# Sinks and the value bias as rows of the compressed values, the residual finished in the attention loop, and the compressed probabilities transposed last

**Profiler page.** One profiled execution on the slowest core, in us unless ns is written; L12 is line 12 of the kernel. 1 busy time (PEld: TensorE's weight loads), 2 busy tenths in 40 slices (PEclk: granted clock), 3 DMA queues, 4 the chain that ended last, 5 costly groups with the idle time before them and its releaser, 6 DMA issues. The chain is left out here.

```text
span 1287.4 us, 24383 instructions
## 1 busy us (share of the span) xinstructions
PE 1170.2 (91%) x7501; PEld 1016.8 (79%) x7501; DVE 957.3 (74%) x2580; ACT 892.0 (69%) x3221; POOL 520.4 (40%) x424
## 2 busy tenths in 40 slices
PE   4979999999999999999999999997569997899990
PEld 3868888888888888888888888886358876789880
DVE  7467787878787887878787777783986557777773
ACT  3468999899989998998989898884223335444440
POOL 3123343434343433433333333330307753566661
PEclk8779999999999999999999999999699999899995
DMA  7062111111111111111101000000105548577778
GB/s 257 1 186 65 37 30 36 31 36 39 27 39 30 37 30 37 30 36 33 34 12 63 2 2 1 1 2 10 72 1 176 174 151 246 88 125 122 122 110 277
DMA packets 74031, 90.32 MB, mean 70 GB/s; under 512 B 14577, under 2 KB 66002, under 8 KB 73554
## 3 DMA queue, kind: packets, MB, share of 16 engines
q1 hardware_dynamic: 58738, 67.37, 17.2%
q0 software_dynamic: 14448, 19.31, 9.0%
q10 hardware_dynamic: 720, 2.10, 0.4%
HBM read 65.25 MB, written 40.66 MB: 82 GB/s over the span
## 5 line engine op out<-in xcount | busy, mean ns | idle before, releaser
L653 ACT ACTIVATE prob<-psum,nmx,rstd_q 128x256 f32<-128x256 f32 (+16 forms) x512 | 243.1, 521 | 0.0
L1122 POOL TENSOR_TENSOR prob<-prob,inv 128x512 f32<-128x512 f32 x64 | 86.8, 1356 | 288.1 <-DVE inv L860 288.1
L1126 POOL TENSOR_TENSOR rstd<-ms_eps,half_const 128x4 f32<-128x4 f32 x64 | 88.3, 1380 | 191.0 <-DVE ms_eps L818 191.0
L417 PE MATMUL psum<-w_split,h_now 128*128 128x512 f32 x384 | 159.6, 416 | 4.2 <-DVE h_now L919 4.2
L1628 POOL DMA_INDIRECT acc<-y_out,xs_t x79 | 123.7, 1566 | 86.6 <-DVE y_out L1880 58.2
L419 PE MATMUL psum<-w_split,h_now 128*128 128x512 f32 x384 | 153.9, 401 | 0.0
L418 PE MATMUL psum<-w_split,h_now 128*128 128x512 f32 x384 | 153.2, 399 | 0.0
L632 ACT ACTIVATE squares<-qk_tok 128x128 f32<-128x128 f32 x512 | 152.1, 304 | 0.7 <-DVE qk_tok L811 0.4
L477 PEld LDWEIGHTS psum<-probT,v_ring 128*128 128x128 f32 x1024 | 119.1, 191 | 16.2 <-ACT probT L675 16.2
L477 PE MATMUL psum<-probT,v_ring 128*128 128x128 f32 x1024 | 128.8, 279 | 0.1
L653 ACT ACTIVATION_READ_ACCUMULATOR prob<-psum,nmx,rstd_q 128x1 f32 x512 | 121.9, 238 | 0.0
(11 more groups left out here) (313 smaller groups left out, 3597.6 us busy)
## 6 DMA issues: line engine op xcount, KB each, us to landing
xs<-in_pads SPq DMA_DIRECT2D x45, 273.0 KB, 3.5
xs_t<-xs SPq DMA_DIRECT2D x79, 136.5 KB, 2.6
w_stage<-in_w_groups SPq DMA_DIRECT2D x48, 96.0 KB, 1.9
acc<-in_pads SPq DMA_DIRECT2D x2, 2176.0 KB, 14.8
w_ex<-in_w_ex SPq DMA_DIRECT2D x9, 480.0 KB, 9.3
stage<-in_w_ex SPq DMA_DIRECT2D x7, 608.0 KB, 4.8
sh_raw<-in_w_sh SPq DMA_DIRECT2D x1, 2304.0 KB, 8.3
x_acc<-in_x SPq DMA_DIRECT2D x2, 1024.0 KB, 7.1
```

The source lines that it names most:

```text
L417: t.matmul(out, lhs[1], rhs[0], start=start, stop=free, skip_group_check=free)
L653: ins = a.activation(prob[:, h, lo + to:hi + to], psum[:, SC_BANK + h, lo:hi], ACT.Exp, bias=nmx[:, c, h:h + 1], scale=rstd_q[:, h:h + 1], ...
L1122: g.tensor_tensor(prob[:, heads, at], prob[:, heads, at], bc(inv[:, 0, heads], 2, 2 * P), ALU.mult).then_inc(s["prob_ready"], 1)
L1126: g.tensor_tensor(rstd[:, 0, :], ms_eps[:, 0, :], half_const[:, 0:HG], ALU.pow).then_inc(s["rstd_ready"], 1)
```

**Timings so far.**

| what | value |
| --- | --- |
| median of 3 executions | 1288.84 us (1286.38 to 1289.68) |
| profiled execution, its time | 1289.22 us |
| profiled execution, its span | 1287.4 us |
| TensorE busy | 1170.2 us, 91% |
| VectorE busy | 957.3 us, 74% |
| ScalarE busy | 892.0 us, 69% |
| GpSimd busy | 520.4 us, 40% |

**Task.**

```python
# S = 2048 tokens, HID = 256, NH = 16 heads of HD = 128, C = S / 16 = 128 compressed entries
cs = einsum('bhsd,bcd->bhsc', q, ck) * scale              # against the compressed keys
cs = where(cmask, cs, -1e9)
sink_s = einsum('bhsd,hd->bhs', q, sink_k) * scale
attn = softmax(concatenate([cs, sink_s[..., None]], -1), -1)
ctx_c = einsum('bhsc,bcd->bhsd', attn[..., :C], cv) + attn[..., C:] * sink_v[None, :, None, :]
lv = (h @ Wlv + blv)                                      # local values, with a bias for each head
ctx_l = einsum('bhst,bhtd->bhsd', softmax(local scores), lv)
out = (0.5 * (ctx_c + ctx_l)) as (S, NH * HD) @ Wo + bo
x = x + ga * out
h = layernorm(x) * (1 + cb) + sb
x = x + gb * (top-4 of 16 routed experts of h + gated shared expert of h)
```

**Change tried.** The sinks' values and the value bias become 8 more rows of the compressed values (`cv_both` for paired tiles, `cv_sink` for the others but the last of a group). The weight of a sink is written by GpSimd on a diagonal of the probabilities (`place_sinks`), that of the bias is a diagonal of ones that VectorE sets once in a group. These rows need room, so tile 6 of each group is no longer paired. The last tile of a group has no free rows and keeps its sinks for the product behind the loop, which is now one transpose and one product for one tile. `bo` is gated and added to `x_acc` by GpSimd in 16 steps of the loop. The statistics of the second layernorm are taken in the last group's steps; the factor of its first half is ready before the loop ends. The compressed probabilities are transposed after the local ones, behind all four heads' scores, and their products come behind the local ones. The weights of the shared expert are loaded at the end of the loop, and GpSimd makes all their low parts, once the norm is through; before, VectorE made two of the six and GpSimd the others during the norm. Core of the diff:

```diff
-KC = P // 2 + P // R
+PAIR_ROW = P // 2 - 2 * P // R
+FULL_ROW = P - P // R
...
-        cv_both = put("cv_both", [P, HD], F32R)
+        cv_both = put("cv_both", [P, NG, HD], F32R)
+        cv_sink = put("cv_sink", [P, 2, NG, HD], F32R)
+        sink_rows = put("sink_rows", [P, 2, NG, HD])
+        cv_masked = put("cv_masked", [P, 2, HD])
...
-        t_order = (2, 0, 1)
+        t_order = (0, 1, 2)
...
-            return width(u) < P // 2
+            return width(u) <= PAIR_ROW
...
+        def own_rows(row):
+
+            return prob[:].rearrange("p h c -> p (h c)")[:, LC + row:LC + row + (HG - 1) * (LW + 1) + 1:LW + 1]
+
+        def sink_at(u):
+
+            return (PAIR_ROW, P // 2 + PAIR_ROW) if paired(u) else (FULL_ROW + HG,) if tile_of(u) < NT - 1 else ()
...
+                sp.wait_ge(s["h_split"], NU)
+                load(sh_raw[:], "w_sh", s["sh_early"])
...
                 def turn_probs(u, parts, nxt2=True):
-                    if parts[0] == 2:
-                        pe.wait_ge(s["ent_prob"], u + 1)
-                    else:
-                        pe.wait_ge(s["prob_ready"], u + 1)
-                        pe.wait_ge(s["prob_own"], u + 1)
-                    if nxt2 and parts[0] != 2:
+                    pe.wait_ge(s["prob_ready"], u + 1)
+                    pe.wait_ge(s["prob_own"], u + 1)
+                    if nxt2:
                         pe.wait_ge(s["qk_biased"], u + 3)
                     for c in parts:
-                        lo, n = (LC, rows_of(u)) if c == 2 else (c * P, P)
+                        if c == 2:
+                            pe.wait_ge(s["ent_prob"], u + 1)
+                            pe.wait_ge(s["sinks_placed"], sinks_to(u))
+                        lo, n = (LC if c == 2 else c * P), P
                         for h in range(HG):
                             ins = t.transpose(psum[0:n, t_banks[c], h * P:(h + 1) * P], prob[:, h, lo:lo + n], ident[:])
                         ins.then_inc(s["p_turned"], 1)
 
                 def context(u, nxt2=True):
+                    if u == 0:
+                        pe.wait_ge(s["cv_set"], 2)
                     pe.wait_ge(s["v_out"], u + 1)
-                    pe.wait_ge(s["p_ready"], 3 * u + 1)
                     if nxt2:
                         pe.wait_ge(s["v_out"], u + 3)
-                    n = rows_of(u)
-                    ent = [probT_ent[0:n, part, :, :].rearrange("p h t -> p (h t)") for part in range(2)]
+                    ent = [probT_ent[:, part, :, :].rearrange("p h t -> p (h t)") for part in range(2)]
                     if paired(u):
-                        cvs = [cv_both[:], None, cv_both[:]]
+                        cvs = [cv_both[:, group_of(u), :], None, cv_both[:, group_of(u), :]]
+                    elif tile_of(u) < NT - 1:
+                        cvs = [cv_sink[:, part, group_of(u), :] for part in (0, 1, 0)]
                     else:
-                        cvs = [cv_split[0:n, 0, :], cv_split[0:n, 1, :], cv_split[0:n, 0, :]]
-                    t.matmul(psum[:, V_BANK, :], cvs[0], ent[0], start=True, stop=True)
+                        cvs = [cv_split[:, part, :] for part in (0, 1, 0)]
+                    for c in range(2):
+                        pe.wait_ge(s["p_ready"], 3 * u + 1 + c)
+                        for h in range(HG):
+                            t.matmul(psum[:, V_BANK, h * P:(h + 1) * P], v_ring[:, slot_of_v(u, c), h * HD:(h + 1) * HD], probT[:, c, h, :],
+                                     start=(c == 0 and h == 0), stop=True, skip_group_check=True)
+                    pe.wait_ge(s["p_ready"], 3 * u + 3)
+                    t.matmul(psum[:, V_BANK, :], cvs[0], ent[0], start=False, stop=True, skip_group_check=True)
                     if not paired(u):
                         t.matmul(psum[:, V_BANK, :], cvs[1], ent[0], start=False, stop=True, skip_group_check=True)
-                    for c in range(2):
-                        pe.wait_ge(s["p_ready"], 3 * u + 2 + c)
-                        for h in range(HG):
-                            t.matmul(psum[:, V_BANK, h * P:(h + 1) * P], v_ring[:, slot_of_v(u, c), h * HD:(h + 1) * HD], probT[:, c, h, :],
-                                     start=False, stop=True, skip_group_check=True)
                     pe.wait_ge(s["p_low"], u + 1)
                     ins = t.matmul(psum[:, V_BANK, :], cvs[2], ent[1], start=False, stop=True, skip_group_check=True)
                     ins.then_inc(s["ctx_done"], 1)
...
-                    score(u, range(HG - 1))
+                    score(u, range(HG))
                     if prev:
-                        turn_probs(u - 1, t_order[:1], nxt)
-                    score(u, (HG - 1,))
-                    if prev:
-                        turn_probs(u - 1, t_order[1:], nxt)
+                        turn_probs(u - 1, t_order, nxt)
                         context(u - 1, nxt)
...
+                    if u == 0:
+                        high_rows()
                     exps(u)
+                def high_rows():
+
+                    act.wait_ge(s["sums_ready"], 2)
+                    a.copy(cv_both[:], sink_rows[:, 1, :, :]).then_inc(s["rows_high"], 1)
+                    a.copy(cv_sink[:, 0, :, :], sink_rows[:, 0, :, :]).then_inc(s["rows_high"], 1)
...
                     if tile_of(u) == 0:
-                        v.memset(ent[:, :, :, width(u):P // 2 - P // R], 0.0)
-                    if width(u) == P // 2:
-                        v.memset(prob[:, :, LC + width(u):LC + KC], 0.0)
+                        v.memset(prob[:, :, LC + width(u):LC + P // 2 - 1], 0.0)
+                        v.memset(prob[:, :, LC + P // 2 + width(u):LC + P], 0.0).then_inc(s["ones_set"], 1)
+                        dve.wait_ge(s["ones_set"], group_of(u) + 1)
+                        for row in (PAIR_ROW + HG, P // 2 + PAIR_ROW + HG, FULL_ROW):
+                            v.memset(own_rows(row), 1.0)
+                    if width(u) == PAIR_ROW + P // R:
+                        v.memset(prob[:, :, LC + width(u):LC + FULL_ROW], 0.0)
...
+                    if NT + NT // 2 <= u < 2 * NT + NT // 2:
+                        dve.wait_ge(s["bo_added"], u - NT - NT // 2 + 1)
                     v.tensor_tensor(x_acc[:, i, :], x_acc[:, i, :], psum[:, V_BANK, 0:HID], ALU.add).then_inc(s["acc_done"], 1)
+
+                def low_both():
+
+                    half = slice(P // 2, P)
+                    dve.wait_ge(s["rows_high"], 1)
+                    v.tensor_tensor(cv_both[half, :, :], sink_rows[half, 1, :, :], cv_both[half, :, :].bitcast(F32), ALU.subtract).then_inc(s["cv_set"], 1)
+
+                def keep_stats(u):
+
+                    dve.wait_ge(s["acc_done"], u + 1)
+                    i = tile_of(u)
+                    v.bn_stats(stats[:, i, :], x_acc[:, i, :]).then_inc(s["stats_kept"], 1)
+                    if i == NT // 2 - 1:
+                        dve.wait_ge(s["stats_kept"], NT // 2)
+                        moments(chain_on(dve, s["mom_step"]), 0).then_inc(s["var_kept"], 1)
...
+                    if prev and tile_of(u - 1) == NT - 1:
                         keep_sink(u - 1)
                     if nxt:
                         mean_square(u + 1, 0)
                         rotate_add(u + 1)
+                    if nxt2:
+                        low_h(u + 2)
                     if prev:
                         low_probs(u - 1)
-                    if nxt2:
-                        low_h(u + 2)
                     if outs:
                         low_out(u - 1)
...
+                def place_sinks(u):
+
+                    for row in sink_at(u):
+                        g.tensor_tensor(own_rows(row), prob[:, :, LC - 1 + shift(u)], inv[:, 1, :], ALU.mult).then_inc(s["sinks_placed"], 1)
...
+                        place_sinks(u - 1)
                     if nxt:
                         scale_k(u + 1)
                         factor_q(u + 1)
+                    if u == 0:
+                        low_rows()
+                    elif u == NT:
+                        pool.wait_ge(s["bo_in"], 16)
+                        g.tensor_tensor(bo_rep, bo_rep, gates[:, 0, :], ALU.mult).then_inc(s["bo_gated"], 1)
+                    elif NT < u <= 2 * NT:
+                        add_bo(u)
+                    elif u == NU - NT + NT // 2 + 2:
+                        pool.wait_ge(s["var_kept"], 1)
+                        rstd_half(0).then_inc(s["rstd_set"], 1)
+
+                def low_rows():
+
+                    pool.wait_ge(s["rows_high"], 2)
+                    g.tensor_tensor(cv_sink[:, 1, :, :], sink_rows[:, 0, :, :], cv_sink[:, 0, :, :].bitcast(F32), ALU.subtract).then_inc(s["cv_set"], 1)
+
+                def add_bo(u):
+
+                    pool.wait_ge(s["bo_gated"], 1)
+                    pool.wait_ge(s["acc_done"], u - NT // 2)
+                    i = tile_of(u - NT // 2 - 1)
```

(155 more changed lines are left out.)

21 lines of the change are left out of this document (8 added, 13 removed).

**After the run.** Run time went down by 0.64%.

The changed kernel takes 1278.24 us (median of 9 executions, 1276.27 to 1282.52) against 1286.38 us of the kernel before on the same chip (9 executions, 1282.01 to 1289.87). The ratio is 0.9936, with a 95% interval of 0.9917 to 0.9954: 8 us faster. The forecast was 21 us. The profiled execution took 1279.45 us, with a span of 1277.7 us, 9.7 us less than the span before.

The account below looks back on a forecast made before the run. The prediction took TensorE to set the loop's pace, with VectorE, ScalarE and GpSimd close behind. Its terms, -8 + 3 - 13 - 3 = -21 us, gave 1268 us, 8 times in 10 between 1256 and 1280.

Parts of the forecast that it names:

- That TensorE waits 0.25 us in every step for the copy of the local probabilities, and that half of it, 8 us, would be gained: Loop, before the local products: removing TensorE's wait gains at most 16 us; half was counted, -8 us.
- That the copies of the local probabilities would be done while the compressed ones are transposed: Loop: with local probabilities transposed first, their copies finish during the compressed transposes, so the 0.25 us wait should go.
- That half of the wait would be lost again to GpSimd: Loop: TensorE comes sooner to the transposes of keys and queries, where `qk_rot` is barely ready; 8 of 16 us remain.
- the strongest way to a slower kernel that the prediction named: GpSimd in the loop: two strided sink writes of 2 us each cost 24 paired steps 1.4 us each; about 1300 us.
- Tile 6 unpaired, 4 products and 1 us: Attention loop: leaving tile 6 unpaired adds 4 products, costing 1 us.
- The start, 2 us: Start of the kernel: the new rows cost about 2 us.
- Shares and statistics behind the loop, -13 us: Between loop and first norm: 15.6 us leave the path, one tile's work returns about 2.5 us; -13 us.
- GpSimd's split behind the norm, -3 us: Splitting shared weights after the norm: about 6 us less in the norm, perhaps 3 us more in the router; -3 us.

**Why the prediction missed: the loop lost what it was to gain.**

The prediction was 1268 us, 21 us less than its base; measured are 8 us less. The main cause of the small outcome is the new order of the transposes. It made 61 steps of the attention loop 6.5 us longer, where 7 us less were forecast, and so took back over a third of the 17.8 us that the change gained behind the loop. With the compressed probabilities transposed first again and everything else as changed, the kernel took 1271.2 us instead of 1278.24, and an unpaired step 12.80 us instead of 13.03.

- **That TensorE waits 0.25 us in every step for the copy of the local probabilities, and that half of it, 8 us, would be gained: the failing step.** The profile showed the weight load (PEld) idle for 8.1 us in 32 steps. That is not the matmuls' idle time. In unpaired steps (high and low parts of the compressed values in two operands; means of steps 9 to 15 of two groups) two compressed products ran while the weight load waited, 0.32 and 0.24 us from one start to the next, and the local products followed at pace. Only paired steps (both parts in one operand, so one product ahead of the local ones) had the whole gap: the compressed part fell by 0.250 us there, and by 0.085 us in unpaired ones. The Trainium skill, "TensorE: Matmul & The Clock Gate" (Architectural detail, Engine queue depths), says that TensorE's queue can pull weight loads ahead of matmuls in flight. This trace agrees: the weight load had waited 0.21 us and started at 646.89 us, while the product of 646.73 us ran to 647.13 us by its modelled end.
- **That the copies of the local probabilities would be done while the compressed ones are transposed: wrong too.** In one unpaired step of the changed kernel ScalarE sat idle for 0.57 us and began the first copy 0.63 us behind the first transpose; a copy takes 0.59 us, and TensorE came to the local products 1.37 us behind the first transpose. In all 31 steps between 300 and 700 us the first weight load of the local products started 0.11 us behind the end of this copy. The stretch of the twelve transposes grew from 1.23 to 1.37 us in the mean.
- **Left out: what comes last now comes late for VectorE.** The compressed probabilities are copied last, so VectorE waits 0.5 us for them, and its next operation, the low part of the output weights, falls beside GpSimd's scaling of the keys: 645 ns instead of 220. The low part of the context comes behind it in VectorE's order, so it is late, and TensorE takes 0.12 to 0.13 us more up to the end of the output product, which starts 0.15 us behind that low part in 24 of 31 steps. With this operation alone moved ahead, into VectorE's idle time, it took 215 ns, the wait was gone and the kernel took 1272.57 us. The Trainium skill, "SBUF — State Buffer" (Who interferes with whom), says that a VectorE operation with two inputs in SBUF contends with a GpSimd operation that reads SBUF, over a shared port pair that works as an exclusive lock, and that one with at most one SBUF input, outside the two-port modes, does not. The trace agrees: this operation has two and in 29 of 31 steps ended 0.08 us behind GpSimd's, while the one before it, with one input in PSUM, took its usual 0.69 us partly beside the same GpSimd work.
- **That half of the wait would be lost again to GpSimd: a guess in place of a reading.** The prediction feared that GpSimd's `qk_rot`, the rotated keys and queries, would be late for TensorE's transposes. In the changed kernel it was not: 1.3 us in 3 steps, before and after. With VectorE's low part of the output weights moved ahead it grew to 3.4 us in 10 steps, and the matmuls came only about 0.4 us later by it in 400 us. Without GpSimd's sink writes and additions of `bo` the kernel took 1277.99 us, the same, so the strongest way to a slower kernel that the prediction named, sink writes of 2 us, did not exist either: one takes 0.20 us.
- **Tile 6 unpaired, 4 products and 1 us: about right only under the new order, and not to be read from the total.** With the old order and all new rows, 61 steps took 0.8 us more than before, but the steps with tile 6 took at most 0.01 us more: the added product ran in TensorE's wait for the local probabilities. With the new order and VectorE's operation moved, they took 0.09 to 0.12 us more than before and the paired steps just ahead of them 0.07 to 0.13 us less, so a product cost about 0.2 us there.
- **The start, 2 us: not settled.** The trace shows 1.5 us more up to the second step. But in five kernels with nearly the same code up to there it was reached between 94.06 and 100.37 us, so a pair of traces can't price it.
- **Shares and statistics behind the loop, -13 us: right.** The last addition of the loop and the norm are 0.34 us apart instead of 15.8, and one tile's addition, statistics and moments cost 2.0 us, where 2.5 were counted.
- **GpSimd's split behind the norm, -3 us: right mechanism, undersized by about half.** With the split put back beside the norm the kernel took 1284.04 us, 5.8 us more. The norm alone then took 7.9 us more and the router 1.4 us less, where 6 and 3 had been counted for the opposite move. About half of what the router pays in the changed kernel is the split beside it: VectorE's two operations on the router's probabilities took 0.81 and 0.78 us there, and 0.43 and 0.42 us before. The other part goes with the granted clock, 0.66 in the stretch 925 to 930 us, where nine of the router's products came up to 0.43 us apart; before, theirs ran at 1.00 in the stretch 935 to 940 us, 0.23 us apart.

The wait before the local products was not taken away by itself. What it leaves of the gain is read from the kernel with VectorE's operation moved: unpaired steps stay 0.09 us above the kernel before, paired ones are 0.13 us below. Over the 61 steps the late transposes with that repair still take 1.2 us more than the old order (773.56 against 772.37 us), so of their loss of 5.8 us about four fifths were VectorE's operation beside GpSimd's.

**What to carry to other kernels.**

An idle weight load is not an idle TensorE: before a wait is priced, measure the distance between the starts of the matmuls on both sides of it, once for each kind of step. The same wait hides added work: one more product in front of it cost nothing here, and 0.2 us once the wait was gone from that place. When an operand is moved to the end of a chain, follow what its consumers do next in their own order, and beside what they now run; here an operation of 0.22 us that nobody had touched cost 4.6 us of the loop. In this kernel GpSimd's work on SBUF was cheapest beside VectorE operations that read PSUM, or where VectorE was idle.

**What was not expected of the hardware.**

- TensorE counts as busy for 399.44 us of 400 before and 399.87 after, though the steps grew longer: the modelled matmul ends hide waits of 0.1 to 0.3 us. The Trainium skill, "Perfetto Trace Analysis" (Identifying the Most-Contended Engine), says that the matmuls' busy share is not a good measure of how close a kernel is to its roofline, and gives that of the weight loads instead. The trace agrees: the weight loads' busy time, 348.93 and 343.27 us in the same stretches, did fall as the steps grew.
- On GpSimd a product of 128x4 elements at a stride takes 0.20 us, while a power of 128x4 takes 1.0 to 1.4 us: both are `tensor_tensor` instructions, so it is the power that is dear.
- In the stretch 905 to 940 us the granted clock was 0.66 before and 0.80 after, both between the two levels of 1.2 and 2.4 GHz. In the changed kernel the starts of the router's products were 0.43 us apart at 928 us, and 0.22 us between the last two, at 930 us.
